# State-space stage: chunks of u as the stationary operand, Toeplitz taps as the moving one, two groups side by side, the result turned back and added in place

## The edit

The lags are stored in falling order, and the kernel by lag is built with the lag on the partitions: 64 products with the powers as the stationary operand and four columns moving, and one product that adds D times the scale. It is evicted once and written to memory in pieces of 32 bytes, eight channels side by side. The tiles of u are kept in the order chunk, sequence. Groups are taken two at a time. For each group of a pair the states of 64 chunks are stationary and the powers, spread by GpSimd to four blocks of 128 columns with zeros for the other channels, move 512 columns; for each channel its 64 chunks of u are stationary and 128 columns of the Toeplitz block move, read in reverse with a step of eight elements. The first group of a pair writes partitions 0 to 63 of a bank, the second 64 to 127. ScalarE copies the bank, TensorE turns it by four transposes, and VectorE multiplies u by the reciprocal of its RMS scale and adds the turned result into it. The second reading and normalisation of x are gone; the statistics are taken from u after the last pair, and u is stored.

```diff
-    "kpad": ((D, 2 * P), F32),
+    "kpad": ((D // 8, 2 * P, 8), F32),
...
-    c["lags"] = np.tile(np.arange(P + 1, dtype=np.float32)[None], (P, 1))
+    c["lags"] = np.tile(np.arange(P, -1, -1, dtype=np.float32)[None], (P, 1))
+    c["last_row"] = (step == P - 1).astype(np.float32)[None]
...
-        x_in = sb("x_in", [P, NX, D * 4])
-        bias = sb("bias", [P, TILES])
+        PAIRS, NT, NW, NY = G // 2, 4, 4, 4
+        hankel = [sb(f"hankel{i}", [P, P, 8]) for i in range(NT)]
+        spread = [sb(f"spread{i}", [P, 4, P]) for i in range(NW)]
+        turned = [sb(f"y_rows{i}", [P, 512]) for i in range(2)]
...
+                for dst, src in ((d_row, d["L1_attn_D_ssm"]), (s_row_, d["L1_attn_scale1"])):
+                    sp.dma_start(dst[:, :, :], src.rearrange("(o i g) -> o g i", o=1, i=4)).then_inc(s_in, 16)
...
-                sp.dma_start(u[:, b * CH:(b + 1) * CH, :], x1_d[:, b * CH:(b + 1) * CH, :]).then_inc(s_x[b], 16)
+                sp.dma_start(u_bc[:, b, :, :], x1_d[:, b * CH:(b + 1) * CH, :]).then_inc(s_x[b], 16)
...
-            sp.dma_start(kpad[:, P:2 * P].rearrange("(k p) t -> p k t", p=P), zeros[:, :].rearrange("p (k t) -> p k t", k=2)).then_inc(s_z, 16)
-            kp = kpad[:, 0:P].rearrange("(i g) t -> i g t", i=4)
-            for m in range(G // 4):
-                sp.wait_ge(s_kd, m + 1)
-                sp.dma_start(kp[:, 4 * m:4 * m + 4, :], kern[:, m % 2]).then_inc(s_kz[m % 2], 16)
+            sp.dma_start(kpad[:, P:2 * P, :].rearrange("a x c -> a (x c)"), zeros[:, :]).then_inc(s_z, 16)
+            sp.wait_ge(s_ks, 1)
+            with nc.allow_non_contiguous_dma(reason="the kernel by lag, 32 bytes a piece, once"):
+                sp.dma_start(kpad[:, 0:P, :].rearrange("a x c -> x a c"), kern[:, :].rearrange("x (a c) -> x a c", c=8)).then_inc(s_kz, 16)
...
             sp.wait_ge(s_z, 16)
-            for h in range(2):
-                sp.wait_ge(s_kz[h], 16 * G // 8)
-            for g in range(G):
-                if g >= NT:
-                    sp.wait_ge(s_flip, g - NT + 1)
-                src = bass.AP(kpad.tensor, g * 2 * P, [[1, P], [G * 2 * P, 4], [1, P]])
-                sp.dma_start(hankel[g % NT][:, :, :], src).then_inc(s_t[g % NT], 16)
-            def piece(n):
-                return x_in[:, n, :].rearrange("p (t h) -> p t h", t=4)
+            sp.wait_ge(s_kz, 16)
+            for p in range(PAIRS):
+                if p >= NT:
+                    sp.wait_ge(s_y, p - NT + 1)
+                src = bass.AP(kpad.tensor, p * 2 * P * 8, [[8, P], [1, P * 8]])
+                sp.dma_start(hankel[p % NT][:, :, :].rearrange("p a c -> p (a c)"), src).then_inc(s_t[p % NT], 16)
...
+            sp.wait_ge(s_xa, PAIRS)
             for q in range(Q):
-                n = q % NX
-                sp.wait_ge(s_xa, 4 * q + 4)
-                sp.dma_start(xa_q[q], piece(n)).then_inc(s_out[n], 16)
-                if 1 <= q <= Q - NX:
-                    sp.wait_ge(s_stat, 4 * q)
-                    m = (q - 1) % NX
-                    sp.wait_ge(s_out[m], 16)
-                    sp.dma_start(piece(m), x1_q[q - 1 + NX]).then_inc(s_xr[m], 16)
+                sp.dma_start(xa_q[q], u_bc[:, q // 2, 4 * (q % 2):4 * (q % 2) + 4, :]).then_inc(s_out, 16)
...
-                if g >= 2:
-                    pool.wait_ge(s_y, g - 1)
-                nc.gpsimd.tensor_copy(toep[g % 2][:, :, :], hankel[g % NT][:, :, ::-1]).then_inc(s_flip, 1)
+                if g % 16 == 0:
+                    pool.wait_ge(s_pw, g // 16 + 1)
+                if g >= NW:
+                    pool.wait_ge(s_y, g // 2 - 1)
+                nc.gpsimd.tensor_tensor(spread[g % NW][:, :, :], powers[:, g, 0:P].unsqueeze(1).to_broadcast([P, 4, P]),
+                                        quad_ones[:, :].unsqueeze(2).to_broadcast([P, 4, P]), ALU.mult).then_inc(s_sp, 1)
...
+            act.wait_ge(s_kp, 1)
+            nc.scalar.activation(kern[:, :], bank[0][:, 0:D], ACT.Copy).then_inc(s_ks, 1)
             for m in range(8):
                 act.wait_ge(s_sl, m + 1)
-                nc.scalar.activation(state[:, 8 * m:8 * m + 8], bank[m][:, :].rearrange("p (g b c) -> p g b c", g=8, b=B), ACT.Copy).then_inc(s_sle, 1)
-            for n in range(NX):
-                act.dma_start(x_in[:, n, :].rearrange("p (t h) -> p t h", t=4), x1_q[n]).then_inc(s_xr[n], 16)
-            with act.Fori(0, G // 16) as h:
-                for r in range(2):
-                    act.wait_ge(s_y, 16 * h + 8 * r + 8)
-                    for i in range(4):
-                        uv = u[:, :, G * i:G * i + G].rearrange("p t g -> p g t")
-                        nc.scalar.activation(uv[:, bass.ts(2 * h + r, 8), :], bank[4 * r + i][:, :].rearrange("p (g t) -> p g t", g=8), ACT.Copy).then_inc(s_ye, 1)
-            act.wait_ge(s_bias, 1)
-            with act.Fori(0, Q // NX) as h:
-                for n in range(NX):
-                    act.wait_ge(s_xr[n], 16 * h + 16)
-                    for j in range(4):
-                        t = 4 * (NX * h + n) + j
-                        xt = x_in[:, n, j * D:(j + 1) * D]
-                        nc.scalar.activation(xt, xt, ACT.Identity, bias=bias[:, bass.ds(t, 1)], scale=rstd[:, bass.ds(t, 1)]).then_inc(s_xn, 1)
+                nc.scalar.activation(state[:, 8 * m:8 * m + 8, 1:, :], bank[m][:, :].rearrange("p (g c b) -> p g c b", g=8, b=B), ACT.Copy).then_inc(s_sle, 1)
+            for p in range(PAIRS):
+                act.wait_ge(s_y, p + 1)
+                if p >= 2:
+                    act.wait_ge(s_yt, p - 1)
+                nc.scalar.activation(turned[p % 2][:, :], bank[p % NY][:, :], ACT.Copy).then_inc(s_ye, 1)
...
+            nc.vector.reciprocal(undo[:, :].rearrange("p (c b) -> p c b", b=B), rms[:, :].rearrange("p (b c) -> p c b", c=CH)).then_inc(s_xn, 1)
...
-            nc.vector.tensor_tensor(d4[:, :], d4[:, :], s4[:, :], ALU.mult).then_inc(s_dve, 1)
-            dve.wait_ge(s_dve, 12)
-            for m in range(G // 4):
-                dve.wait_ge(s_x[4 * m // CH], 16)
-                for t in range(4 * m, 4 * m + 4):
-                    nc.vector.tensor_scalar(u[:, t, :], u[:, t, :], mom[:, t, 0:1], rms[:, t:t + 1], ALU.subtract, ALU.mult).then_inc(s_u, 1)
-                dve.wait_ge(s_ks, m + 1)
-                nc.vector.tensor_tensor(kern[:, m % 2, :, P - 1], kern[:, m % 2, :, P - 1], d4[:, 4 * m:4 * m + 4], ALU.add).then_inc(s_kd, 1)
+            nc.vector.tensor_tensor(d_row[:, :, :], d_row[:, :, :], s_row_[:, :, :], ALU.mult).then_inc(s_dve, 1)
+            for t in range(TILES):
+                if t % CH == 0:
+                    dve.wait_ge(s_x[t // CH], 16)
+                    dve.wait_ge(s_dve, 4)
+                nc.vector.tensor_scalar(u[:, slot(t), :], u[:, slot(t), :], mom[:, t, 0:1], rms[:, t:t + 1], ALU.subtract, ALU.mult).then_inc(s_u, 1)
             dve.wait_ge(s_act, 4)
             dve.wait_ge(s_sle, 8)
             wb = w128[:, :].unsqueeze(2).to_broadcast([P, G, B])
             step = 1
             for c in range(1, CH):
-                nc.vector.tensor_tensor(carry[:, :, :], state[:, :, :, c - 1], wb, ALU.mult).then_inc(s_scan, 1)
+                nc.vector.tensor_tensor(carry[:, :, :], state[:, :, c, :], wb, ALU.mult).then_inc(s_scan, 1)
                 dve.wait_ge(s_scan, step + 1)
-                nc.vector.tensor_tensor(state[:, :, :, c], state[:, :, :, c], carry[:, :, :], ALU.add).then_inc(s_scan, 1)
+                nc.vector.tensor_tensor(state[:, :, c + 1, :], state[:, :, c + 1, :], carry[:, :, :], ALU.add).then_inc(s_scan, 1)
                 dve.wait_ge(s_scan, step + 2)
                 step += 2
-            dve.wait_ge(s_ye, G // 2)
-            with dve.Fori(0, Q // NX) as h:
-                for n in range(NX):
-                    for j in range(4):
-                        t = 4 * (NX * h + n) + j
-                        xt = x_in[:, n, j * D:(j + 1) * D]
-                        dve.wait_ge(s_xn, t + 1)
-                        nc.vector.tensor_tensor(xt, xt, u[:, t, :], ALU.add).then_inc(s_xa, 1)
-                    for j in range(4):
-                        t = 4 * (NX * h + n) + j
-                        dve.wait_ge(s_xa, t + 1)
-                        nc.vector.bn_stats(st[:, t, :], x_in[:, n, j * D:(j + 1) * D]).then_inc(s_stat, 1)
+            for p in range(PAIRS):
+                dve.wait_ge(s_y, p + 1)
+                up = u[:, :, :].rearrange("p t (i g) -> p i g t", i=4)[:, :, 2 * p:2 * p + 2, :]
+                for e in range(2):
+                    ins = nc.vector.tensor_tensor(up[:, :, e, :], up[:, :, e, :], undo[:, :].unsqueeze(1).to_broadcast([P, 4, TILES]), ALU.mult)
+                ins.then_inc(s_xn, 1)
+                dve.wait_ge(s_xn, p + 2)
+                dve.wait_ge(s_yt, p + 1)
+                ty = bank[NY + p % NY][:, :].rearrange("p (i e t) -> p i e t", i=4, e=2)
+                for e in range(2):
```

(120 more changed lines are left out.)

## What the kernel has to compute

```python
def ssm_scan(u, A_ssm, B_ssm, C_ssm, D_ssm):          # u: 8 x 1024 x 256, 16 states per channel
    dt = exp(linspace(log(0.001), log(0.1), 16))
    dA = exp(-exp(A_ssm) * dt)
    dB = B_ssm * (1.0 - dA) / exp(A_ssm)
    def step(s, u_t):
        s = s * dA + u_t[..., None] * dB
        return s, einsum('bdn,dn->bd', s, C_ssm)
    s, ys = scan(step, 0, u over time)
    return ys + u * D_ssm
xn = layernorm(x)
xa = xn + ssm_scan(rmsnorm(xn, scale1), A_ssm, B_ssm, C_ssm, D_ssm)
```

## Where the time went without the edit

| what | us |
|---|---|
| median of 3 runs (3580.62 to 3585.07) | 3584.71 |
| the profiled execution's own time | 3583.72 |
| its span | 3581.8 |
| first product that builds the kernel by lag (L848) | 485.6 |
| first product of the local states (L857) | 514.3 |
| first product of the loop over groups (L868) | 562.4 |
| end of the last copy out of that loop's banks (L739) | 878.5 |
| first instruction of the next stage (L1302) | 928.2 |
| TensorE busy over the span | 3137.6 (88%) |

### Its profile

How to read it: one execution, slowest core, us unless ns; L and a number is a source line. 1 busy time by engine, 2 the same in 40 slices (tenths; PEclk the granted TensorE clock), 3 DMA queues, 4 the chain that set the end, 5 groups by cost and what they waited for, 6 DMA issues and landing times. The chain is left out here.

```text
span 3581.8 us, 62005 instructions
## 1 busy us (share of the span) xinstructions
PE 3137.6 (88%) x23855; PEld 2440.0 (68%) x23855; DVE 2125.6 (59%) x4155; ACT 1392.2 (39%) x1967; POOL 692.6 (19%) x672
## 2 busy tenths in 40 slices
PE   5999748997298599999999968859999999879997
PEld 4999626886277355555555537759899999868886
DVE  5444341001698588888888838845555665466554
ACT  0211141012233277777777754412222222144544
POOL 1222210110244000000000017710000000065655
PEclk8999865555699699999999988779999999989998
DMA  3000234554477766666666426322221221134444
GB/s 117 25 23 23 71 119 82 54 54 72 155 248 244 124 97 100 104 93 97 100 103 92 76 85 201 125 96 71 72 71 60 71 71 48 45 118 125 119 124 94
DMA packets 307228, 346.38 MB, mean 97 GB/s; under 512 B 92690, under 2 KB 255799, under 8 KB 306704
## 3 DMA queue, kind: packets, MB, share of 16 engines
q1 hardware_dynamic: 284704, 304.81, 37.5%
q0 software_dynamic: 12288, 26.51, 2.8%
q10 hardware_dynamic: 9984, 11.55, 1.0%
HBM read 213.90 MB, written 134.77 MB: 97 GB/s over the span
## 5 line engine op out<-in xcount | busy, mean ns | idle before, releaser
L1656 ACT ACTIVATE at_prob<-at_ring 128x1024 f32<-128x1024 f32 x576 | 574.0, 1024 | 255.0 <-PE at_ring L1800 207.5
L1705 DVE TENSOR_REDUCE at_top_a<-at_ring 128x2 f32<-128x1024 f32 (+1 forms) x448 | 468.2, 1070 | 126.8 <-PE at_ring L1774 74.4
L1027 ACT ACTIVATE moe_act_raw<-moe_h_bank,moe_b 128x512 f32<-128x512 f32 x256 | 176.0, 689 | 525.7 <-PE moe_h_bank L1152 525.1
L1774 PE MATMUL at_ring<-at_k,at_q 48*128 48x512 f32 (+3 forms) x1536 | 316.6, 423 | 29.9 <-DMA at_k<-scratch_parts 24.7
L1820 PE MATMUL at_pv<-at_prob,at_v_a 128*32 128x512 f32 (+3 forms) x3072 | 308.2, 496 | 1.7 <-ACT at_pv_sb L1663 0.9
L1795 PE MATMUL at_ring<-at_q,at_k 50*128 50x512 f32 (+3 forms) x1536 | 299.2, 409 | 9.0 <-DMA at_q<-at_top_row 9.0
L1169 PE MATMUL moe_o_bank<-moe_w_h,moe_act_h 128*128 128x256 f32 x1024 | 292.4, 286 | 0.0
L1170 PE MATMUL moe_o_bank<-moe_w_l,moe_act_h 128*128 128x256 f32 x1024 | 289.7, 283 | 0.0
L1171 PE MATMUL moe_o_bank<-moe_w_h,moe_act_l 128*128 128x256 f32 x1024 | 289.7, 283 | 0.0
L1795 PEld LDWEIGHTS at_ring<-at_q,at_k 50*128 50x128 f32 x1536 | 146.2, 187 | 141.1 <-ACT at_prob L1656 56.6
L1774 PEld LDWEIGHTS at_ring<-at_k,at_q 48*128 48x128 f32 x1536 | 149.6, 191 | 135.6 <-issue 51.8
(11 more groups left out here) (315 smaller groups left out, 7173.8 us busy)
## 6 DMA issues: line engine op xcount, KB each, us to landing
scratch_parts<-qkv_part SPq DMA_DIRECT2D x128, 256.0 KB, 2.2
at_q<-scratch_parts SPq DMA_DIRECT2D x192, 128.0 KB, 6.6
at_k<-scratch_parts SPq DMA_DIRECT2D x192, 128.0 KB, 7.2
ssm_hankel<-scratch_kpad SPq DMA_DIRECT2D x64, 256.0 KB, 6.0
scratch_expert_in<-at_zeros SPq DMA_DIRECT2D x32, 512.0 KB, 10.9
moe_xin<-scratch_expert_in SPq DMA_DIRECT2D x32, 512.0 KB, 4.0
scratch_expert_out<-moe_res SPq DMA_DIRECT2D x32, 512.0 KB, 2.9
fin_x<-scratch_x SPq DMA_DIRECT2D x32, 512.0 KB, 5.9
```

The lines of the kernel that those rows point to most:

```text
L1656: nc.scalar.activation(prob[(NG * k + g) % 3][n][:, :, :], scores, ACT.Exp).then_inc(s_exp, 1)
L1705: ins = nc.vector.tensor_reduce(to[:, qt % 4, :, a], rows[:, :, c:c + width], AX_X, ALU.max, negate=True)
L1774: ins = nc.tensor.matmul(tile[:, 512 * e + c:512 * e + c + width], q_s[v][r, a, qt * P:qt * P + P], k_s[v][r, a, lo:lo + width], start=Tru ...
```

## Timing with the edit

Faster: a run takes 6.0% less time than it did.

| what | before, us | after, us |
|---|---|---|
| median (4 runs each) | 3584.89 | 3368.22 (3366.81 to 3369.66) |
| ratio, 95% interval | | 0.9396 (0.938 to 0.9413) |
| span of the profiled execution | 3581.8 | 3365.0 |
| loop over the groups, first product to end of the last copy | 316.1 | 114.8 |
| end of the last copy to the next stage | 49.7 | 31.3 |

A forecast was written before the change was run, and what follows sets the result against it. The prediction took TensorE's loop over the groups, with 128-column weight loads at clock 0.50, as the bound. It summed 3585 - 180 - 18 + 25 = 3412, plus 13 for strided access: 3425 us, range 3365 to 3510.

The forecast's parts named there:

- What bounds the loop: TensorE's loop over the 64 groups, 316 us: not arithmetic, but a 128-column weight load per 64-column product, clock 0.50.
- The loop's saving: Loop over the groups: 4 us a pair, halves one after the other, some 135 us in all; about 180 us saved.
- The limit if the halves overlap: Loop over the groups: GpSimd's two expansions a pair, about 1.3 us each, become the limit, 83 us.
- The tail: After the loop: from 50 us to about 32; reload and second normalisation go, 22.3 us of statistics stand alone.
- The prologue: Ahead of the loop: kernel build 37 us instead of 28, low clock left for the local states; 25 us allowed.
- The 13 us for strided access: Added to the summed kernel time, because copies of 512 elements took 3.1 us beside strided products.
- The way to slower: Loop: clock stays 0.50, 32-byte stride halves the sixteen's moving rate; 11.5 us a pair, 368 us, kernel 3645; slower 0.04.

## Afterwards

### Why the prediction came out as it did

The main cause of the gain is that the old loop, at a granted clock of 0.50, was paced by weight loads, and that the swap of operands leaves fewer and narrower ones. With 64 instead of 128 columns loaded by each of the 1024 instructions (and half the rows in each result), the kernel took 3474.7 us, and the old loop shortened by 109 us at the same granted clock of 0.50: 0.107 us per instruction for 64 columns, so by proportion (an estimate) 0.21 of its 0.305 us was load, some 218 of 313 us. The new kernel measures the same price a second time: while it builds the kernel by lag, 128 instructions that load 128 columns and move only four took 27.5 us at 0.50, 0.215 each. The new loop has 640 product instructions and 128 transposes, each product load is 64 columns wide and is followed by 128 or 512 moving columns, and the loop took 115 us. Why the old loop did not hide its loads behind its moves is open.

- **What bounds the loop** was said to be 128-column loads at a clock of 0.50. Right for some 0.21 of each instruction's 0.305 us, as the run with narrower loads shows.
- **The loop's saving** was put at 180 us from 4 us a pair of groups, products running one after another; it was 201, with 3.57 us a pair. The prices came from a stage at a clock of 1.00, and the clock did rise to 1.00, 4 us into the loop. Two terms were off in opposite ways, so that 4 came near 3.57 is in part luck. The state products of the two halves overlap: four instructions took 0.91 us where the sum had 1.76. The sixteen Toeplitz instructions took 2.07 us where it had 1.76, because their taps lie 32 bytes apart; with neighbouring taps they took 1.24. With the halves issued one behind the other the kernel took 3423.2 us, so alternating them gave 55 of the 217 us.
- **The limit if the halves overlap** was said to be GpSimd's spreading, 83 us. That step missed: the halves do overlap, and yet TensorE paced the loop, busy for 115.4 of 115.5 us; GpSimd was busy for 62.6 of them and waited for TensorE. With the taps' step taken away the next limit was VectorE, busy 19.80 of 20 us.
- **The tail** was put at 32 us instead of 50; it was 31.3 instead of 49.7, the statistics 21.0 of it.
- **The prologue** was to lose 25 us; it lost 2.0, the step most in error. The kernel build's 128 instructions took 27.5 us, 0.215 each and not 0.29, so from its first product to the first of the local states 29.2 us passed instead of 28.7. It cost time in another way: it began 10.4 us later, since its first product waits for one that VectorE works out behind all the powers. The local states, feared to run at the low clock, had it at 0.86 over ten microseconds and then at 1.00; from their first product to the scan they took 3.4 us less than before, for a reason that no run here shows. The scan, with the eight sequences now neighbours, took 0.69 us an operation instead of 1.07 and gave 5.3 us back. 10.4 + 0.4 - 3.4 - 5.3 = 2.1, which is the 2.0 but for rounding.
- **The 13 us for strided access** did not show in the time. Its ground was the old kernel's copies of 512 elements, 3.1 us each beside the products of the local states. The last of the eight, begun when these products were done, took 0.62 us, and the new loop's copies took 0.60 beside its own products. VectorE's strided operations did take 0.92 and 0.74 us, where the old kernel's additions of 256 neighbouring elements took 0.41, but a pair's four sum to 3.32 us and stay behind TensorE's 3.57.
- **The way to slower** named the 32-byte step of the taps and a clock that stays low, 7.0 us for the sixteen. The step did more than halve the rate of one half (0.24 us an instruction against 0.11 for neighbouring columns in an earlier stage), but the other half ran meanwhile, the clock rose within the second pair, and at 0.50 in the first pair the sixteen took only 1.91 us.

The sum by parts: -201.3 - 18.4 + 2.0 = -217.7 against a forecast of -180 - 18 + 25 + 13 = -160; 23 us of the difference is the prologue, 21 the loop, 13 the strided access. The measured 3368.2 us lay inside the range of 3365 to 3510, only 3 us above its lower end.

How much of the gain is the clock's is not settled. Doubling the moving columns of the old loop's Toeplitz products left it at 0.50 and cost 27 us, so the old loop could not be seen at 1.00. Two estimates lie far apart. From the new loop: in its first pair, at 0.50, the wide products took 1.76 us instead of 0.91 and the sixteen took 1.91, no longer than later; that makes 32 x 0.85 = 27 us for a loop at 0.50 throughout, and at most 19 us more if the transposes would double. From the old loop: the next stage's transposes of 128 loaded and 128 moving columns started 0.21 us apart at 0.50 and 0.11 at 1.00; if all prices of the old loop halved like that, its 313 us would be some 156 at 1.00 without any swap. The shares of load width, overlap and clock act on each other and don't add up.

### What to carry to other kernels

Where a loop's products move few columns behind wide weight loads that are not hidden (here at a granted clock of 0.50), count the loaded columns: the operand with fewer columns belongs on the loading side, and if it has 64, two of them side by side run nearly at the price of one (here four instructions of 512 columns took 0.91 us, as long as two in one half). Check the step of the moving operand before trusting its column count, and check which engine stands next in line. When a change reorders data for one loop, look at the small operations ahead of it as well; here the scan's better order paid back half of what the later kernel build cost.

### What the runs showed of the hardware that was not expected

- A granted clock of 0.50 held through 313 us of the old loop in which TensorE was busy for 312.4, and held when the moving columns of its Toeplitz products were doubled or all its loads halved.
- Moving the taps at a step of 32 bytes took away what the clock gives: in the new loop sixteen products took 1.91 us at 0.50 and 2.07 at 1.00, and with neighbouring taps 1.70 and 1.24.
- A copy of 512 elements out of PSUM took 2.98 us beside the products of the local states and 0.60 beside the new loop's products. The last of the eight, begun when the local states' products were done, took 0.60 too, so the slowing goes with the work beside it and not with the copy's own pattern; which part of that work slows it was not tried.
